# Attention with side jobs: each job moved one step later, from an even to an odd step

## The diff under test

Every job's step in the first phase goes up by one, so that all stand at odd steps. In TensorE's list a step's jobs come behind its logits, scores and, in an odd step, its values. The engines that empty a job's bank, and the transfers that are placed relative to a job, follow by one step. The number and form of the instructions stay as they are.

```diff
-SHIFT_STEPS = [2 * NCH * (p + 1) - LAG + 1 for p in range(NPAIR)]
+SHIFT_STEPS = [2 * NCH * (p + 1) - LAG + 2 for p in range(NPAIR)]
...
 JOBS_A = sorted(
-    [(2, "center0", "next"), (4, "center1", "next"), (8, "var", "next"), (12, "rstd0", "next"), (14, "rstd1", "next"),
-     (18, "q0", "next"), (20, "q1", "next"), (22, "k0", "next"), (24, "k1", "next"), (28, "v0", "next"), (30, "v1", "next"),
-     (32, "proj0", "last"), (34, "proj1", "last"), (36, "mean", "last"), (44, "turn0", "last"), (46, "turn1", "last"),
-     (50, "gram", "last"), (54, "fold", "last")]
+    [(3, "center0", "next"), (5, "center1", "next"), (9, "var", "next"), (13, "rstd0", "next"), (15, "rstd1", "next"),
+     (19, "q0", "next"), (21, "q1", "next"), (23, "k0", "next"), (25, "k1", "next"), (29, "v0", "next"), (31, "v1", "next"),
+     (33, "proj0", "last"), (35, "proj1", "last"), (37, "mean", "last"), (45, "turn0", "last"), (47, "turn1", "last"),
+     (51, "gram", "last"), (55, "fold", "last")]
     + [(at % STEPS, f"shift{p}", "this" if at >= 0 else "next") for p, at in enumerate(SHIFT_STEPS)])
```

## The computation

```python
# layer 0: 8 heads of width 16
x_norm = layernorm(x_flat) ; q, k, v = split(x_norm @ qkv_w.T)
attn = softmax(q @ k.T * 16 ** -0.5) ; out = (attn @ v) @ proj_w.T + proj_b + x_flat
# layer 1: grouped whitening
cov = xc @ xc.T / M + EPS * I ; y = weight1 @ isqrt_newton_schulz(cov) @ xc + bias1
# layer 2: group norm, attention with one head of width 128, residual
# layer 3: upsample, leaky relu, downsample
```

## Where the time went without the edit

| | |
|---|---|
| Time before, median of 3 (lowest to highest) | 2917.59 us (2914.70 to 2921.71) |
| The profiled execution, its span | 2918.53 us, 2916.7 us |
| TensorE matmul (PE) busy | 2759.0 us, 95% of the span |
| VectorE (DVE), ScalarE (ACT), GpSimd (POOL) busy | 65%, 59%, 18% |
| PE's share of the chain that ended last | 89% |
| TensorE's waits from 200 to 1600 us: logits (L1121) for ScalarE's exponentials (L745) | 49.6 us in 190 waits, the longest 0.3 us |
| Mean granted TensorE clock, share of full speed | 0.96 |

### Profiler output for the unedited kernel

The page is one execution under the profiler, slowest core; times in us unless marked ns, Lnnn a source line. Parts: engine busy times, 40 slices in busy tenths (PEclk is TensorE's granted clock), DMA queues, the critical chain, the costliest instruction groups (busy, mean ns, idle before and its releaser), DMA issues.

```text
span 2916.7 us, 49454 instructions
## 1 busy us (share of the span) xinstructions
PE 2759.0 (95%) x14986; PEld 1372.1 (47%) x14986; DVE 1883.4 (65%) x2161; ACT 1716.6 (59%) x3200; POOL 527.5 (18%) x629
## 2 busy tenths in 40 slices
PE   5999999999999999999999958999999999999998
PEld 2333333333333333333333334666666666666666
DVE  6788778878877887787788803444444444444444
ACT  1777777777777777776777734444444444444442
POOL 3220221122122112112202001111111111111110
PEclk6899999999999999999999978999999999999998
DMA  3123223222322232332232200000000000000000
GB/s 58 31 60 67 52 50 68 60 44 62 69 49 53 61 60 46 64 68 53 48 66 53 47 20 15 8 15 14 14 14 29 14 14 14 14 14 14 14 8 15
DMA packets 63793, 112.50 MB, mean 39 GB/s; under 512 B 32008, under 2 KB 35080, under 8 KB 63752
## 3 DMA queue, kind: packets, MB, share of 16 engines
q1 hardware_dynamic: 63752, 111.97, 17.7%
HBM read 34.25 MB, written 17.33 MB: 18 GB/s over the span
## 4 chain that ended last, share of the span: by engine, by line
PE 89%; ACT 5%; DVE 2%; issue 1%; DMA 1%; POOL 0%; SPq 0%; ACTq 0%; POOLq 0%; DVEq 0%
PE banks L1121 21%; PE banks L1133 18%; PE banks L1260 8%; PE banks L1272 8%; ACT probs L745 5%; PE banks L1283 4%; PE banks L1219 4%; PE banks L1214 4%; PE banks L1048 2%; PE banks L1230 2%; PE banks L1246 2%; PE banks L1204 2%; PE banks L1045 1%; PE banks L1037 1%; PE banks L1058 1%
## 5 line engine op out<-in xcount | busy, mean ns | idle before, releaser
L901 DVE TENSOR_REDUCE neg_max<-banks 128x1 f32<-128x1024 f32 x1024 | 1236.4, 1222 | 298.0 <-PE banks L1110 293.8
L745 ACT ACTIVATE probs<-banks 128x512 f32<-128x512 f32 x2048 | 1092.8, 599 | 404.4 <-PE banks L1121 401.3
L1121 PE MATMUL banks<-qs,ks 50*128 50x512 f32 x2048 | 790.4, 458 | 61.0 <-ACT probs L745 59.5
L1110 PE MATMUL banks<-ks,qs 48*128 48x512 f32 x2048 | 797.0, 466 | 14.1 <-DMA ks<-parts 10.6
L1121 PEld LDWEIGHTS banks<-qs,ks 50*128 50x128 f32 x2048 | 330.4, 188 | 743.7 <-ACT probs L745 427.4
L1133 PE MATMUL banks<-probs,v_ones 128*32 128x512 f32 x4096 | 562.1, 622 | 0.0
L1110 PEld LDWEIGHTS banks<-ks,qs 48*128 48x128 f32 x2048 | 334.2, 191 | 31.6 <-DVE neg_max L901 17.1
L1260 PE MATMUL banks<-qk 128*128 128x512 f32 x512 | 263.6, 607 | 19.3 <-DVE parts L975 16.8
L991 DVE TENSOR_REDUCE neg_max<-banks 128x1 f32<-128x1024 f32 x128 | 156.7, 1225 | 167.7 <-PE banks L1260 167.7
L1272 PE MATMUL banks<-probs,v_new 128*128 128x512 f32 x512 | 258.9, 603 | 0.0
L790 ACT ACTIVATE qk<-banks,qkv_b 128x512 f32<-128x512 f32 x64 | 44.0, 688 | 251.5 <-PE banks L1246 251.5
(11 more groups left out here) (177 smaller groups left out, 2953.2 us busy)
## 6 DMA issues: line engine op xcount, KB each, us to landing
qs<-parts SPq DMA_DIRECT2D x384, 64.0 KB, 2.3
ks<-parts SPq DMA_DIRECT2D x384, 64.0 KB, 2.3
x_in<-in_x SPq DMA_DIRECT2D x16, 512.0 KB, 3.3
heads_out<-pv SPq DMA_DIRECT2D x256, 32.0 KB
x_res<-in_x SPq DMA_DIRECT2D x16, 512.0 KB, 4.1
inv<-inv_dram SPq DMA_DIRECT2D x16, 512.0 KB
xc_dram<-centered SPq DMA_DIRECT2D x16, 512.0 KB, 4.8
x_in<-xc_dram SPq DMA_DIRECT2D x16, 512.0 KB, 3.5
```

What stands on the lines that cost most here:

```text
L745: nc.scalar.activation(probs[:, g % RING, q, :], banks[:, ring_bank(i, j), :], ACT.Exp, scale=SCALE0).then_inc(s_exp, 1)
L901: nc.vector.tensor_reduce(neg_max[:, p % 2, j, c:c + 1], banks[:, 2 * j:2 * j + 2, :].rearrange("n a m -> n (a m)"), AX_X, ALU.max, negate ...
L1110: ins = nc.tensor.matmul(banks[:, 2 * (t % 2) + k, :], qs[r:r + KROWS, p, c * P:(c + 1) * P], ks[r:r + KROWS, p, k * HALF:(k + 1) * HALF], ...
L1121: nc.tensor.matmul(bank, ks[r:r + KROWS + 2, p, c * P:(c + 1) * P], qs[r:r + KROWS + 2, p, k * HALF:(k + 1) * HALF], start=True, stop=True ...
```

## Forecast, written ahead of the run

TensorE was taken to set the pace in the first phase. Large jobs' 5.8 us less 1.1 us for turns, about 4.7 us for each of 15 elements, made 70 us more: 2986 us, range 2935 to 3025.

## Measured

New time over old: 1.0248, so slower.

The changed kernel takes 2989.99 us (median of four runs, 2985.80 to 2997.29) against 2918.64 us for the kernel before (four runs): 71 us more, ratio 1.0248, 95% interval 1.0224 to 1.0272. The profiled execution took 2985.80 us, its span is 2983.8 us.

What follows compares the result with a forecast made beforehand.

Steps and rivals of the forecast that it cites:

- The main cause: First phase: with jobs out of the even-to-odd gap, a pair takes 2.69 + 1.05 = 3.74 us, 0.37 more than 3.37.
- The twelve large jobs: Eight jobs emptied by ScalarE (0.54 us more each) and four by VectorE (0.37) give 5.8 us per element.
- The other ten about cancel: The ten remaining jobs of an element change the time by about nothing; the short ones hardly cover the wait today.
- Fewer turns between kinds of matmul, 1.1 us back: On TensorE, fewer switches between kinds of matmul should give back some 0.05 us per job, 1.1 us per element.
- The jobs' later users have steps to spare.: Whatever uses a job's result later has slack in steps, so the later jobs delay nothing; no cost was added.
- The clock: Half clock (1.2 GHz) behind the variance job, about 2.5 us per element, may go or come twice: 38 us either way.

## Looking back

### Why the prediction was right, and in which terms it was not

The prediction gave 2986 us (2935 to 3025); 2990 us was measured.

*The main cause.* Before, a job stood between the logits of an even step and those of the odd step, and covered the time in which the odd step's second logits would wait for ScalarE's exponential of the even step: logits and jobs share three banks. The change empties that gap, so every pair of steps, an even one and the odd one behind it, has the wait, and the job comes on top behind the values: 2.69 us for a pair without a job, and 1.06 us for the job. The prediction had this mechanism, and it is shown: pairs with a large job went from 3.37 to about 3.77 us, and with the value matmuls alone put into the gap, the jobs left at their late steps, the pair took 3.37 us again and the kernel 2926.1 us against 2990.0. "Perfetto Trace Analysis" of the Trainium skill, section "Optimization Strategy", says that a gap which repeats on the engine that should be full can mean too few buffers for the next tile; this trace agrees, with 196 waits of logits for the exponential between 200 and 1600 us, 0.24 us each on average. No run varied the number of banks.

*The twelve large jobs.* The prediction added 0.37 us to each, and 0.17 us more to the eight whose bank ScalarE empties, 5.8 us per image. The first was right: 0.35 to 0.37 us in seven of them (second centring, both scalings, both k, first v, first projection). The second was too large. The prediction let the exponential wait for the whole 0.60 us of ScalarE's copy, from 0.19 to 0.79 us behind the logits' start; without a copy it starts at 0.61. In the changed kernel the activation behind a copy starts 0.50 us after the copy does, not 0.60. Behind the first q job the copy starts at 863.15, 0.19 us behind the logits, and the exponential at 863.65, 0.68 behind them; that pair became 0.44 us longer. Behind the second q job, in the next pair of steps, the copy starts after 0.11 us and the exponential after 0.60, as without a copy:

```profile
866.77 0.50 PE L1121 MATMUL banks<-qs,ks 50*128 50x512 f32 x1
...
866.88 0.60 ACT L718 ACTIVATE qk<-banks 128x512 f32<-128x512 f32 x1 [1.17 <-PE banks L1048]
...
867.37 2.06 ACT L745 ACTIVATE probs<-banks 128x512 f32<-128x512 f32 x4
```

The prediction left out two further costs. In the pairs of the first centring, the first q and the Gram matrix (0.47 us each), ScalarE's copy of the finished values (L757) stands ahead of the exponentials, which in the q pair start 859.85 - 859.13 = 0.72 us behind the logits; before, the job in the gap covered that too. In the second projection pair (0.44 us) the logits wait for VectorE to empty the first projection's bank. Without the wait for the shift row, which falls into a v pair, the twelve come to about 4.8 us.

*The other ten about cancel.* They nearly do: Gram matrix, variance, transposes and mean lose 1.1 us per image, the four shift jobs and the fold gain 1.4 us. With those last five alone moved the kernel was faster than before (2910.8 us, ratio 0.9974), and with them alone put back the changed kernel took 3021.4 us.

*Fewer turns between kinds of matmul, 1.1 us back.* No run shows this term: a q job behind the values occupies 1.06 us, and in the gap it occupied 1.05. It should have been zero.

*"The jobs' later users have steps to spare."* This step failed. The third shift row (row maxima that a shift job has transposed) is issued behind a group of loads that waits for the k jobs, so it came late by their step and its own; the logits that need it waited 7.4 us in 13 waits, about 0.6 us per image. With that row issued ahead of the group the wait was gone, and the time 2982.3 us.

*The clock.* The prediction priced the half clock behind the variance job at 2.5 us per image, and left 38 us either way. The granted clock from 110 to 1600 us is 0.98 in both kernels, and the pairs that a stretch at half clock (0.50, 1.2 GHz) touches took 31.9 us beyond their full-clock length in 15 images before (2.1 us per image) and 27.0 us after, so little of the 38 us was used.

That the sum came out so close is in part luck, as the failed terms pull in different ways: the large jobs were put too high by some 1.0 us per image, against the turns (1.1 us) that gave nothing and a wait (0.6 us) that was not foreseen. The prediction's own terms add up to 2988 us, not quite the 2986 that it states.

### What to carry to other kernels

A side job on the busiest engine costs only what it adds beyond a wait that it covers; before moving it, look at what the engine would do in its old place without it. Here a 1.05 us job cost 0.68 us where it stood in a wait, and its full time or a little more elsewhere, while jobs of 0.3 us were better off elsewhere. Compare start-to-start times of the same unit of work, with and without the job, in the profile of before: here that gave 0.37 us per large job ahead of any run, and the changed kernel showed 0.35 to 0.47. Then ask what else the job was covering, such as a copy on another engine.

### What the runs showed that was not expected

A lost 0.4 us per pair hardly shows in TensorE's list of waits: the waits of logits for exponentials went from 49.6 us to 46.6 us between 200 and 1600 us, while the kernel became 71 us slower. The delay lies behind matmuls that still count as running, and appears only as idle time of the weight loads (0.54 us ahead of the one at 863.80) and in the distance between starts.

The half clock (granted 0.50, 1.2 GHz) does not follow the variance job every time. Before, a stretch at 0.50 began some microseconds behind the start of that job in 13 of 15 images; in the changed kernel it did in 10 of 15. There the variance job that starts at 844.13 us is followed by full clock (2.4 GHz); the columns are length, busy us per engine, granted clock, DMA share, GB/s:

```profile
846.40:849.80 3.40, 3.11 (x23) 1.24 (x19) 2.40 (x3) 2.57 (x6) 3.18 (x6) 1.00 0.05 10
849.80:853.20 3.40, 3.24 (x18) 0.94 (x16) 2.71 (x3) 1.83 (x4) 1.22 (x4) 1.00 0.09 34
```

What decides it was not tested. With the short jobs alone moved, the clock was 0.96 against 0.98, and the pairs at half clock took back 16.8 us of the 20.7 us that the move gained in 15 images.
